# The offsets' convolution of a deformable layer: nine products in one group of 32 rows of PSUM

## The chip, the core and the metric

The kernel runs on one core of a Trainium2 chip. The time is device time in microseconds of one execution of the whole program. Five engines work side by side, each through its own instructions in order, and wait for each other by semaphores: TensorE (PE in the rows, its weight loads PEld), VectorE (DVE), ScalarE (ACT), GpSimd (POOL) and SyncE (SP). PE writes to PSUM, which here is one tensor `ps` of 8 banks with 512 float32 columns in each of 128 rows.

## What is computed

The program has two layers, each a mixing step and a small network on every pixel (FFN) with reduced precision, on 32 images of 96 channels and 48x48 pixels. The change is in the mixing step of the second layer, a deformable 3x3 convolution. For every pixel two ordinary 3x3 convolutions give 18 offsets and 9 masks; each of the nine taps then samples the image at its shifted place, with bilinear weights, and the samples go through a 96x96 product per tap:

```python
offset = _conv(x, offset_w, offset_b)                # 3x3, 96 -> 18 channels
mask = jax.nn.sigmoid(_conv(x, mask_w, mask_b))      # 3x3, 96 -> 9 channels
...
for k in range(K * K):
    i, j = (k // K, k % K)
    dy = offset[:, 2 * k]
    dx = offset[:, 2 * k + 1]
    py = base_y[None, :, None] + i * DIL + dy
    px = base_x[None, None, :] + j * DIL + dx
    samp = _bilinear(x, py, px) * mask[:, k][:, None]
...
x = x + _L1_conv_ref(_ln_c(x), ...)
t = t + _L1_ffn_ref(_ln_t(t), ...)
```

## The kernel before

Pass one (the first 11 ms) runs the first layer's mixer. Pass two, `pass_two`, does everything behind it, and the change is in it alone. An image's 2304 pixels are cut into 6 chunks of 384 (`CH`) and, for the gathers, into 18 tiles of 128. A **period** handles one chunk of each of several images: w counts the periods, and u = 0 to 11 are the twelve places in one, four places for each of its three tiles. Every engine walks over the same list `places` of (w, u) and does what stands at each place, so the order on an engine is the order in the code. Counted semaphores (`p_off`, `p_offs`, ...) join them. Four images stand unrolled in a loop of the program.

What a period does, by role:

- c: the rest of the first layer for one chunk, output product (L1585), its FFN (norm, L1552 first product, L1560 second product, residual), then the norm that makes the input of layer two;
- d: that input, `xn`, is written with a border of zeros into SBUF, and its rows, transposed (L1595), are stored by SP to a table in DRAM, each row with the four corners of a sample;
- q: the offsets' convolution of a chunk, which the change is about;
- tiles: POOL gathers, per tile and tap, 128 rows of 4 corners by indirect DMA (L1497) into one of four ring slots `G`. It waits for a slot until PE has transposed what lay there, and at the start of an image until the indices and the stored rows are there. DVE multiplies the corners by the weights (L1788) and adds them up (L1795, L1802), PE transposes the samples (L1515), ACT copies them out (L1665);
- e: the deformable convolution (L1528, nine products of 96x96 in float32) and the second layer's FFN for a chunk;
- f: the result leaves by DMA.

The norm in front of each FFN is a chain over three engines: a centring product (L1535), ACT's square (L1671), a product with the mean (L1542), ACT's logarithm and exponential (L1676, L1679), DVE's multiplication (L1816). "Norm 3" is the one of e: its centring product is at u = 6, its variance at u = 7.

The **offsets' convolution** of a chunk is nine products (3x3 taps) from `xn` [96 channels, 50 rows, 50 columns] with `w_off` [96, 9, 32], whose 27 used columns are 18 offsets and 9 masks and whose other 5 are zero. Products of float32 run in two passes, each with a record of its own. They stand at u = 6, 7 and 8, one **stage** at each place: stage s takes the taps with column offset s, and its three products (row offset i = 0, 1, 2) go to three groups of 32 rows of bank `BM`, `ps[32 * i:32 * i + 32]`. Each group so holds a third of the sum, over the three stages. At u = 9 ACT adds the bias and copies the 96 rows to `offc` (L1726; the bias is zero outside the first 27 rows). At u = 10 PE turns three tiles of 128 pixels round with `offc` as the stationary side and `sel_off` [96, 27] as the moving one (L1630); `sel_off` has a one wherever row mod 32 equals the column, so this product also adds up the three groups. ACT takes the result apart into `offs` and `sig` (L1732, L1733), and DVE makes positions, indices and weights of them once or twice an image.

On PE the stages stand between other work. At u = 6: a transpose of samples, two first FFN products of c, stage 0, norm 3's centring product. At u = 7: stage 1, norm 3's variance product. At u = 8: four transposes, stage 2, the second FFN product of c (L1560), which DVE's residual (L1831) waits for.

Of the kernel before, what the change touches and what calls it, by code (L numbers as in the profile page):

```python
# [11 lines left out]
ACT = mybir.ActivationFunctionType  # L12
AX = mybir.AxisListType

IMAGES, C, H, W = 32, 96, 48, 48
L = H * W
PH, PW = H + 2, W + 2
CH = 8 * W
NCH = L // CH
P = 128  # L20
# [6 lines left out]
TAPS = 9  # L27
# [399 lines left out]
GS = C // CG  # L427
# [892 lines left out]
def pass_two(nc, ps, S, M, Wt, dram, parity, stages, has, image):  # L1320
# [6 lines left out]
    BM, BN, BV, BH, BT, BW = 0, 1, 2, 3, 5, 7  # L1327
# [7 lines left out]
    def of_c(w):  # L1335

        k, p = divmod(w, NCH)
        r, c = (k + 1, p + 1) if p < LASTP else (k + 2, 0)
        return (r, c) if has(r) else None

    def of_d(w):

        k, p = divmod(w, NCH)
        return (k + 1, p) if has(k + 1) else None

    def of_e(w):

        r, c = divmod(w - 1, NCH)
        return (r, c) if has(r) else None

    def of_f(w):

        r, c = divmod(w - 2, NCH)
        return (r, c) if has(r) else None

    def of_q(w):

        r, c = divmod(w - 1, NCH)
        return (r + 1, c) if has(r + 1) else None

    def of_tile(g):
        r, t = divmod(g, NT)
        return (r, t) if has(r) else None
# [5 lines left out]
    def nth(role, w, first=0):  # L1369

        return sum(role(v) is not None for v in range(first, w))

    def in_stages(role, w):
        return w >= 0 and role(w) is not None
# [70 lines left out]
    with nc.Block() as block:  # L1445
# [60 lines left out]
        def _(pe):  # L1506
            def turn_samples(t, part):

                n = 3 * turned_before(t) + part
                if t >= 1:  # L1510
                    pe.wait_ge(S["p_prod"], 2 * nth(of_tile, t - 1) + min(part, 1) + 1)
                if n >= 2:
                    pe.wait_ge(S["p_cols"], n - 1)
                for k in range(4 * part, min(4 * part + 4, TAPS)):
                    m = pe.transpose(ps[0:C, BT + n % 2, (k % 4) * P:(k % 4 + 1) * P], M["G"][:, slot(t - 1), k, 0:C],  # L1515
                                     ident[:])
                m.then_inc(S["p_tturn"], 1)
# [37 lines left out]
            def second(kind, w, w2, done):  # L1555

                if w >= 0:
                    pe.wait_ge(S["p_quant"], NHID * (turn[kind, w] + 1))
                for j in range(NHID):
                    m = pe.matmul(ps[0:C, BV, 0:CH], w2[:, j, :], hq[:, KIND[kind], j, :], start=(j == 0),  # L1560
                                  stop=(j == NHID - 1))
                m.then_inc(S[done], 1)

            for w, u in places:
                c, d, e, f = of_c(w), of_d(w), of_e(w), of_f(w)
                q = of_q(w) if 6 <= u < 11 else None
                nc_, nd, ne, nf, nq = nth(of_c, w), nth(of_d, w), nth(of_e, w), nth(of_f, w), nth(of_q, w)
                t, sub = TILES * w + u // SUBS, u % SUBS
                if of_tile(t - 1) is not None and sub < 3:
                    turn_samples(t, sub)  # L1570
                if e is not None and u == 3:
                    convolve(w)
                if u == 0 and f is not None:
                    if in_stages(of_e, w - 1):
                        pe.wait_ge(S["p_rs3"], ne)
                    if in_stages(of_c, w - 1):
                        pe.wait_ge(S["p_rs2"], nc_)
                    second("e", w - 1, Wt["w2q"][1], "p_lin3")
                if u == 1 and c is not None:
                    pe.wait_ge(S["p_mix"], nc_ + 1)  # L1580
                    if w % NCH == LASTP:
                        pe.wait_ge(S["p_gate"], next_before(w) + 1)
                    if d is not None:
                        pe.wait_ge(S["p_xn"], nd + 1)
                    pe.matmul(ps[0:C, BM, 0:CH], M["wg"][:], M["mix"][:, part(c[1])], start=True,  # L1585
                              stop=True).then_inc(S["p_proj"], 1)
                if u == 1 and d is not None:

                    pe.wait_ge(S["p_xn"], nd + 1)
                    if ne:  # L1590
                        pe.wait_ge(S["p_xq3"], ne)
                    if nq:
                        pe.wait_ge(S["p_osplit"], nq)
                    for r in range(ROWT):
                        m = pe.transpose(ps[0:PT, BN, r * C:(r + 1) * C], M["xflat"][:, r * PT:(r + 1) * PT],  # L1595
                                         ident[0:C, 0:C])
                    m.then_inc(S["p_turn"], 1)
                if u == 3 and c is not None:
                    norm("1", "p_x1", nc_ + 1, M["x_t"][:, part(c[1])], BM)
                if u == 4 and c is not None:  # L1600
                    variance("1", nc_, M["sq"], ("p_rs2", nc_), ("p_yr3", 0 if f is None else nf + 1))
                if u in (5, 6) and c is not None:
                    hidden("c", w, M["xq"], Wt["w1q"][0], "p_xq1", nc_, u - 5)
                if q is not None and u < 9:
                    stage = u - 6
                    if stage == 0:
                        if d is not None:
                            pe.wait_ge(S["p_pad"], nd + 1)
                        if c is not None:
                            pe.wait_ge(S["p_xq1"], nc_ + 1)  # L1610
                        elif d is not None:
                            pe.wait_ge(S["p_xn"], nd + 1)
                        if nq:
                            pe.wait_ge(S["p_offs"], nq)
                    for i in range(3):
                        m = pe.matmul(ps[GS * i:GS * (i + 1), BM, 0:CH], Wt["w_off"][:, 3 * i + stage, :],  # L1616
                                      M["xn"][:, 8 * q[1] + i:8 * q[1] + i + 8, stage:stage + W],
                                      start=(stage == 0), stop=(stage == 2))
                    if stage == 2:
                        m.then_inc(S["p_off"], 1)  # L1620
                if q is not None and u == 10:
                    pe.wait_ge(S["p_offs"], nq + 1)
                    if e is not None:
                        pe.wait_ge(S["p_xq3"], ne + 1)
                    elif d is not None:
                        pe.wait_ge(S["p_row"], nd + 1)
                    if nq:
                        pe.wait_ge(S["p_osplit"], nq)
                    for r in range(TILES):
                        m = pe.matmul(ps[:, BN, 3 * TAPS * r:3 * TAPS * (r + 1)], M["offc"][:, r * P:(r + 1) * P],  # L1630
                                      Wt["sel_off"][:], start=True, stop=True)
                    m.then_inc(S["p_oturn"], 1)
                if u == 6 and e is not None:
                    norm("3", "p_x3", ne + 1, M["x3"][:, part(e[1])], BN)
                if u == 7 and e is not None:
                    variance("3", ne, M["sq3"], ("p_rs1", 0 if c is None else nc_ + 1),
                             ("p_yr3", 0 if f is None else nf + 1))
                if u == 8 and c is not None:
                    pe.wait_ge(S["p_rs1"], nc_ + 1)
                    if e is not None:  # L1640
                        pe.wait_ge(S["p_rs3"], ne + 1)
                    second("c", w, Wt["w2q"][0], "p_lin1")
                if u in (9, 10) and e is not None:
                    hidden("e", w, M["xq3"], Wt["w1q"][1], "p_xq3", ne, u - 9)
                if u == 10 and c is not None:
                    if q is not None:
                        pe.wait_ge(S["p_offs"], nq + 1)
                    norm("2", "p_x2", nc_ + 1, x2[side(c[0])][:, part(c[1])], BM)
                if u == 11 and c is not None:
                    variance("2", nc_, M["sq"], ("p_yr1", nc_ + 1))  # L1650

        @block.scalar
        def _(act):
# [43 lines left out]
            for w, u in places:  # L1697
# [25 lines left out]
                    rounded("c", w, u - 5)  # L1723
                if q is not None and u == 9:
                    act.wait_ge(S["p_off"], nq + 1)
                    act.activation(M["offc"][:], ps[0:C, BM, 0:CH], ACT.Identity,  # L1726
                                   bias=Wt["off_bias"][:]).then_inc(S["p_offs"], 1)
                if q is not None and u == 10:
                    act.wait_ge(S["p_oturn"], nq + 1)
                    turned = ps[:, BN, 0:TILES * 3 * TAPS].rearrange("p (t o) -> p t o", o=3 * TAPS)  # L1730
# [215 lines left out]
```

## Time and profile before

| | us |
|---|---|
| median of three runs | 19291.65 |
| lowest and highest | 19254.77, 19301.43 |
| the profiled execution | 19284.18 |
| its span (first to last instruction) | 19282.4 |
| pass two in it, first gather to last | 8064 |

The page gives the busy share of each engine over the whole span, and the granted clock of TensorE in slices; the two passes share neither their work nor their limits, so pass two is read by itself. A group of instructions stands as line, engine, operation and tiles, with busy time, mean time of one, and then the idle time of the engine just before such an instruction and what ended it. "Issue" there means that the engine waited for nothing that the profile shows, "remote" that a semaphore ended the wait and the profile doesn't see whose. Matmul records have a modelled end, so when a product was really done is read from who waits for it.

### The profile page before, as it was taken

The page shows a single profiled execution, that of the slowest core. Times are in us where ns is not written, and L with a number is a line of the kernel's source. Part 1 is how long each engine was busy: PE and PEld are TensorE (multiplying, and loading weights), DVE is VectorE, ACT ScalarE, POOL GpSimd, SP SyncE. Part 2 cuts the span into 40 slices and gives each one's busy share as a digit, 9 for nine tenths or more (in the row PEclk, how much of TensorE's full clock was granted, in tenths as well). Part 3 has the DMA queues.
Part 4 walks back from the last instruction along what each step waited for, and adds up shares of the span by engine and source line. Part 5 has one row for each costly group of instructions (what it writes and reads, how often), then busy time and mean ns, then how long its engine had stood idle before and what let it go on. Part 6 is the DMA issues. An engine that isn't in the chain of part 4 may idle for free. (4 is left out here: it accounts for less than half of the span.)

```text
span 19282.4 us, 180335 instructions
## 1 busy us (share of the span) xinstructions
PE 14439.1 (75%) x51055; PEld 6870.1 (36%) x51055; DVE 14217.1 (74%) x16313; ACT 9040.7 (47%) x16414; POOL 12840.4 (67%) x9604
## 2 busy tenths in 40 slices
PE   7878777787878777787777467776776777767775
PEld 3433333333333333333333223333333333333332
DVE  5787887878788887878788556676666667666666
ACT  4555555555555555555554334343443434434333
POOL 3666666666666666666666467777777777777777
PEclk8889888898989888888988766666666666666666
DMA  2333333333333333333333345555555555555554
GB/s 60 89 91 91 92 88 94 89 89 90 88 93 90 90 91 89 91 88 90 89 91 90 85 132 159 153 160 152 157 154 149 156 151 159 155 158 150 152 157 130
DMA packets 1294617, 2228.69 MB, mean 116 GB/s; under 512 B 712841, under 2 KB 756125, under 8 KB 1281629
## 3 DMA queue, kind: packets, MB, share of 16 engines
q1 hardware_dynamic: 893022, 1086.35, 21.9%
q0 software_dynamic: 368640, 1076.24, 19.3%
q10 hardware_dynamic: 32256, 56.64, 1.0%
q8 instruction: 454, 7.44, 0.2%
q14 instruction: 245, 2.01, 0.0%
HBM read 1493.27 MB, written 271.92 MB: 92 GB/s over the span
## 5 line engine op out<-in xcount | busy, mean ns | idle before, releaser
L1497 POOL DMA_INDIRECT G<-corners,idx x5184 | 6055.7, 1168 | 2249.9 <-issue 1661.5
L1271 POOL TENSOR_TENSOR hc<-h,crep 128x768 f32<-128x768 f32 x2304 | 4181.1, 1816 | 3651.6 <-DVE h L1071 2254.7
L710 PE MATMUL ps<-hc,sel 128*96 128x512 f32 (+1 forms) x9216 | 3921.2, 554 | 654.9 <-POOL hc L1271 498.9
L1055 DVE TENSOR_TENSOR ps<-dxr,ps 128x768 f32<-128x768 f32 x2304 | 2187.5, 949 | 1524.6 <-PE ps L699 1437.7
L1071 DVE TENSOR_TENSOR_SCAN h<-decay,carry,ps 128x768 f32<-128x768 f32 x1536 | 2776.8, 1808 | 215.8 <-ACT decay L893 154.8
L710 PEld LDWEIGHTS ps<-hc,sel 128*96 128x96 f32 x9216 | 1534.1, 182 | 2589.8 <-issue 1753.3
L1788 DVE TENSOR_TENSOR G<-G,ps 128x1536 f32<-128x1536 f32 (+1 forms) x1152 | 2237.3, 1943 | 217.5 <-DMA G<-corners,idx 183.2
L893 ACT ACTIVATE decay<-dtr,a_neg 128x768 f32<-128x768 f32 x2304 | 2120.6, 926 | 262.1 <-DVE h L1071 241.9
L699 PE MATMUL ps<-bq,pick 96*128 96x512 bf16 (+1 forms) x4608 | 1257.4, 358 | 1215.3 <-DVE h L1071 903.4
L1528 PE MATMUL ps<-cols_t,w_def 96*96 96x384 f32 x3456 | 1445.5, 583 | 347.8 <-ACT prow L1716 187.2
L790 PE MATMUL ps<-xcp,w_local 96*96 96x384 f32 x3456 | 1527.6, 566 | 3.3 <-ACT local_c L965 1.4
L1515 PE MATMUL ps<-ident,G 128*96 128x128 f32 x5184 | 1227.4, 365 | 225.5 <-PEq L162 146.8
L1071 DVE TENSOR_TENSOR_SCAN h<-decay,ps 128x768 f32<-128x768 f32 x768 | 1341.4, 1747 | 60.5 <-ACT decay L893 34.1
L1671 ACT ACTIVATE sq<-ps 96x384 f32<-96x384 f32 x576 | 282.0, 490 | 2348.9 <-PE ps L1535 1567.2
L1816 DVE TENSOR_TENSOR xq<-ps,rs 96x384 fp8e5<-96x384 f32 x384 | 212.4, 553 | 1451.3 <-ACT rs L1679 1041.8
L901 ACT ACTIVATE carry<-h 128x1 f32<-128x1 f32 x1536 | 304.3, 198 | 2085.9 <-DVE h L1071 1985.4
L1542 PE MATMUL ps<-sq,mean 96*96 96x384 f32 x1152 | 798.5, 790 | 635.6 <-ACT sq L1671 489.5
L740 PE MATMUL ps<-xnp,w_conv 97*96 97x384 f32 x3456 | 1246.8, 497 | 4.7 <-ACT x_in L930 2.5
L1795 DVE TENSOR_TENSOR G<-G 128x768 f32<-128x768 f32 (+1 forms) x1152 | 1190.3, 1047 | 1.1
L1515 PEld LDWEIGHTS ps<-ident,G 128*96 128x96 f32 x5184 | 883.0, 174 | 800.0 <-issue 633.2
L1665 ACT ACTIVATE cols_t<-ps 96x512 f32<-96x512 f32 (+1 forms) x1728 | 828.6, 480 | 706.5 <-PE ps L1515 313.0
L699 PEld LDWEIGHTS ps<-bq,pick 96*128 96x128 bf16 x4608 | 384.6, 103 | 1993.6 <-DVE h L1071 1135.4
(217 smaller groups left out, 22823.9 us busy)
## 6 DMA issues: line engine op xcount, KB each, us to landing
crep<-c_rows SPq DMA_DIRECT2D x3072, 96.0 KB
dtr<-rel SPq DMA_DIRECT2D x2304, 96.0 KB
dxr<-mag SPq DMA_DIRECT2D x2304, 96.0 KB
corners<-prow SPq DMA_DIRECT2D x1536, 72.0 KB
G<-corners,idx POOLq DMA_INDIRECT x5184
x_in<-in_x SPq DMA_DIRECT2D x32, 864.0 KB
local_all<-local_c ACTq DMA_DIRECT2D x192, 144.0 KB
sim<-sorted_rows SPq DMA_DIRECT2D x32, 864.0 KB, 5.9
```

What stands on the lines that cost most here:

```text
L699: m = pe.matmul(wide(bank_of(("step", s)), P)[:, a:b], Wt["pick"][:, ng, :], bq[:, q % 2, a:b], start=True, stop=True)
L710: m = pe.matmul(wide(BY, C)[:, a:b], Wt["sel"][:, cg, :], hc[:, v % HC, a:b], start=(v % ROUND == 0), stop=(v % ROUND == ROUND - 1))
L740: m = pe.matmul(ps[0:C, BV, 0:CH], Wt["w_conv"][:, t, :], xn[0:C + 1, 8 * c + t // 3:8 * c + t // 3 + 8, t % 3:t % 3 + W], start=(t == 0), ...
L790: m = pe.matmul(ps[0:C, BV, 0:CH], Wt["w_local"][:, t, :], xpad[:, 8 * c + t // 3:8 * c + t // 3 + 8, t % 3:t % 3 + W], start=(t == 0), st ...
L893: act.activation(decay[:, s % 3, :], dtr[:, q % 2, cg, :], ACT.Exp, scale=Wt["a_neg"][:, direction(q)[0], ng, cg:cg + 1]).then_inc(S["s_de ...
L1055: dve.tensor_tensor(drive, dxr[:, q % 2, cg, :], drive, ALU.mult).then_inc(S["s_drive"], 1)
L1071: dve.tensor_tensor_scan(along(h[:, v % HR, :], k), along(decay[:, v % 3, :], k), along(wide(bank_of(("step", v)), P), k), first, ALU.mult ...
L1271: pool.tensor_tensor(hc[:, s % HC, :], h[:, s % HR, :], crep[:, g % CRING, :], ALU.mult).then_inc(S["s_weighted"], 1)
L1497: pool.indirect_dma_start(M["G"][:, slot(g), k, :], None, dram["tables"][side(r)], bass.IndirectOffsetOnAxis(M["idx"][side(r)][:, t, k:k + ...
L1515: m = pe.transpose(ps[0:C, BT + n % 2, (k % 4) * P:(k % 4 + 1) * P], M["G"][:, slot(t - 1), k, 0:C], ident[:])
L1528: m = pe.matmul(ps[0:C, BN, 0:CH], Wt["w_def"][:, k, :], M["cols"][:, of_e(w)[1] % 2, k, :], start=(k == 0), stop=(k == TAPS - 1))
L1788: dve.tensor_tensor(rows, rows, by.to_broadcast([P, (k1 - k0) * CORNERS, C]), ALU.mult).then_inc(S["p_mul"], 1)
```

## The change

All three products of a stage now write the same 32 rows, `ps[0:32]`, and the nine products of the three stages are one sum, begun by the first and ended by the ninth. ACT copies 32 rows, and the turning products read 32 rows of `offc` and `sel_off`, whose first 32 rows are an identity. Sizes in SBUF, places, semaphores and the order on every engine are as before. In the built program a product of L1616 has a tile of 128x32 of TensorE's array at column 0, 32 or 64 before and at column 0 now; a product of L1630 has the whole array, 128x128, before and a tile of 32x128 now.

```diff
                     for i in range(3):
-                        m = pe.matmul(ps[GS * i:GS * (i + 1), BM, 0:CH], Wt["w_off"][:, 3 * i + stage, :],
+                        m = pe.matmul(ps[0:GS, BM, 0:CH], Wt["w_off"][:, 3 * i + stage, :],
                                       M["xn"][:, 8 * q[1] + i:8 * q[1] + i + 8, stage:stage + W],
-                                      start=(stage == 0), stop=(stage == 2))
+                                      start=(stage == 0 and i == 0), stop=(stage == 2 and i == 2))
...
                     for r in range(TILES):
-                        m = pe.matmul(ps[:, BN, 3 * TAPS * r:3 * TAPS * (r + 1)], M["offc"][:, r * P:(r + 1) * P],
-                                      Wt["sel_off"][:], start=True, stop=True)
+                        m = pe.matmul(ps[:, BN, 3 * TAPS * r:3 * TAPS * (r + 1)], M["offc"][0:GS, r * P:(r + 1) * P],
+                                      Wt["sel_off"][0:GS], start=True, stop=True)
...
                     act.wait_ge(S["p_off"], nq + 1)
-                    act.activation(M["offc"][:], ps[0:C, BM, 0:CH], ACT.Identity,
-                                   bias=Wt["off_bias"][:]).then_inc(S["p_offs"], 1)
+                    act.activation(M["offc"][0:GS], ps[0:GS, BM, 0:CH], ACT.Identity,
+                                   bias=Wt["off_bias"][0:GS]).then_inc(S["p_offs"], 1)
```

`GS` is 32, `C` 96, `TILES` 3, `TAPS` 9, `W` 48.

## Rows read from the trace of the kernel before

**Rows 1.** The page: busy time, share of the span and instructions of each engine.
```profile
PE 14439.1 (75%) x51055; PEld 6870.1 (36%) x51055; DVE 14217.1 (74%) x16313; ACT 9040.7 (47%) x16414; POOL 12840.4 (67%) x9604
```
**Rows 2.** Windows: pass two, its busy sums, granted clock, DMA share, GB/s.
```profile
11179.00:19243.00 8064.00, 5723.21 (x18736) 2694.87 (x18736) 5410.87 (x7744) 3171.20 (x7074) 6055.71 (x5184) 0.67 0.54 154
```
**Rows 3.** Groups by line: POOL's gathers; DVE's multiplications (from the page).
```profile
L1497 POOL DMA_INDIRECT G<-corners,idx x5184 | 6055.7, 1168 | 2249.9 <-issue 1661.5 <-DMA corners<-prow 390.1 <-PE ps L1515 161.9
...
L1788 DVE TENSOR_TENSOR G<-G,ps 128x1536 f32<-128x1536 f32 (+1 forms) x1152 | 2237.3, 1943 | 217.5 <-DMA G<-corners,idx 183.2
```
**Rows 4.** Waits of POOL in pass two: total, times, longest.
```profile
POOL G L1497 <- DMA corners<-prow: 390.1, 19, 242.2
POOL G L1497 <- PE ps L1515: 145.0, 63, 11.2
```
**Rows 5.** Timeline of a middle period: start, length, operation, count, idle before.
```profile
15008.74 0.15 PEld L1616 LDWEIGHTS ps<-xn,w_off 96*32 96x32 f32 x6 [0.17 <-issue]
15008.74 0.85 PE L1616 MATMUL ps<-xn,w_off 96*32 96x384 f32 x6
...
15011.01 1.59 PE L1535 MATMUL ps<-x,centring 96*96 96x384 f32 x2 [1.43 <-DVE x L1811]
...
15012.54 1.50 PE L1616 MATMUL ps<-xn,w_off 96*32 96x384 f32 x6
15012.65 0.49 ACT L1671 ACTIVATE sq<-ps 96x384 f32<-96x384 f32 x1 [3.30 <-PE ps L1535]
...
15013.97 1.60 PE L1542 MATMUL ps<-sq,mean 96*96 96x384 f32 x2
...
15016.35 1.50 PE L1616 MATMUL ps<-xn,w_off 96*32 96x384 f32 x6
...
15016.77 0.55 DVE L1816 TENSOR_TENSOR xq<-ps,rs 96x384 fp8e5<-96x384 f32 x1 [2.76 <-ACT rs L1679]
...
15018.12 1.16 PE L1560 MATMUL ps<-hq,w2q 128*96 128x384 fp8e5 x3 [0.27 <-ACT hq L1693]
...
15019.84 0.32 DVE L1831 TENSOR_SCALAR z<-y,b2q 96x384 f16<-96x384 f16 x1 [0.86 <-issue]
```
**Rows 6.** Windows in that period; the third number from the end is the clock.
```profile
15008.80:15009.50 0.70, 0.70 (x7) 0.09 (x6) 0.70 (x2) 0.54 (x2) 0.58 (x1) 1.00 0.86 235
15012.60:15013.90 1.30, 1.30 (x7) 0.13 (x6) 1.30 (x4) 0.49 (x1) 1.00 (x2) 0.50 0.26 57
15020.20:15021.20 1.00, 0.19 (x2) 0.00 (x0) 1.00 (x2) 1.00 (x3) 0.69 (x2) 1.00 0.40 128
```
**Rows 7.** Timeline: first period's three stages together; L1528's nine products at full clock.
```profile
11086.67 4.06 PE L1616 MATMUL ps<-xn,w_off 96*32 96x384 f32 x18
...
15034.71 6.02 PE L1528 MATMUL ps<-cols_t,w_def 96*96 96x384 f32 x18 [0.94 <-issue]
```
**Rows 8.** The stages' records: by line (min/median/max); by form in pass two.
```profile
L1616 PE MATMUL ps<-xn,w_off x3456: 485/846/851, 11086.7 to 19035.5; 96*32 96x384 f32 x192
...
L1616 PE MATMUL ps<-xn,w_off 96*32 96x384 f32 x3438 | 774.8, 769 | 0.0
```
**Rows 9.** By form in pass two: centring products of norm 2 and 3; ACT's copy.
```profile
L1686 ACT ACTIVATE h<-ps 128x384 f16<-128x384 f32 x1122 | 516.6, 491 | 226.6 <-issue 101.1 <-PE ps L1552 79.3 <-remote 42.5
...
L1535 PE MATMUL ps<-x,centring 96*96 96x384 f32 x750 | 512.7, 781 | 195.1 <-DVE x L1811 124.9 <-issue 70.0
```
**Rows 10.** L1630 and ACT behind it: first period, a middle one, waits in pass two.
```profile
11092.91 1.48 PE L1630 MATMUL ps<-sel_off,offc 96*128 96x27 f32 x6 [1.04 <-ACT offc L1726]
...
11094.42 0.22 ACT L1732 ACTIVATE offs<-ps 128x54 f32<-128x54 f32 x1 [1.57 <-PE ps L1630]
...
15021.31 0.85 PE L1630 MATMUL ps<-sel_off,offc 96*128 96x27 f32 x6 [0.92 <-issue]
...
15025.21 0.22 ACT L1732 ACTIVATE offs<-ps 128x54 f32<-128x54 f32 x1 [3.31 <-remote]
...
ACT offs L1732 <- remote: 413.0, 142, 3.5
```

## The prediction

> **What bounds the kernel now.** I began with the page's shares: PE 75%, DVE 74%, POOL 67%, none full [rows 1]. The change sits in pass two alone, so the next view is the sum over that stretch, from the first gather to the last: 8064 us, with POOL busy 6056, PE 5723, DVE 5411, and the granted TensorE clock at 0.67 [rows 2]. It holds 32 images of 6 periods, so a period is 8064 / 192 = 42.0 us.
>
> Two loops of nearly equal speed share this stretch. The first is POOL, which only issues gathers: 5184 of 1168 ns, and before nearly every one a small gap that its row puts down to issue, 1661.5 us in all [rows 3]. 6056 + 1661 is 7717 us of 8064; its real waits are the rest, 390.1 us on the stored table rows, which includes 242 us before pass two's first gather, and 145.0 on PE for a free ring slot [rows 4]. The second loop is the consumer: DVE, PE and ACT hand each chunk back and forth. Its only wait for POOL is DVE's wait for a landed gather, and the row of the first multiplication has that at 217.5 us in all [rows 3]. So the consumer is held by itself for 8064 - 217 = 7847 us, 97% of the stretch. POOL looks fuller, but four ring slots let it run ahead; where the consumer gets slower, POOL waits for slots, and the stretch gets longer. A microsecond added to the consumer's chain in each period is therefore 192 us, less the 217 us that the consumer now spends waiting.
>
> Then one period in order of time [rows 5], to see whether the convolution lies on that chain. Stage 0 ends, PE waits 1.43 us for DVE's x, and norm 3 follows. Stage 1 begins at 15012.54, and ACT's square, which the variance product waits for, ends at 15013.14; but the variance starts only at 15013.97, right behind stage 1. The reader sees PE as the late one here. After it DVE stands idle 2.76 us until ACT's rs comes, and multiplies xq. Stage 2 ends at about 15017.85, the second FFN product starts 0.27 us later, and DVE then idles 0.86 us for its result. So stages 1 and 2 are on the chain with a cover of 0.27 us, and stage 0 lies behind a wait of about 1.4 us.
>
> **What the change costs, part by part.**
> The convolution: each stage now sends three products of 96x32, each in two passes over 384 columns, to three groups of 32 columns that run at once. Six records take 1.50 us at half clock and 0.85 at full [rows 5, 6]; that is two pass times, not six. Afterwards they go to one group, and run one behind another as the nine products of L1528 do: six pass times in place of two, four more per stage. A pass time at half clock is 0.64 us: the first period's three stages, back to back, are six groups in 4.06 us, of which some 0.2 is the tail of the last. At full clock L1528 makes 18 passes in 6.02 us, 0.334 each [rows 7]. So a stage costs 4 x 0.64 = 2.57 us more at half clock, 4 x 0.334 = 1.34 at full. The records' mean of 769 ns lies between 485 (full) and 846 (half) [rows 8]: (769 - 485) / (846 - 485) = 79% at half. A stage costs 0.79 x 2.57 + 0.21 x 1.34 = 2.31, three cost 6.93 us a period.
>
> What hides some of it: the wait before norm 3 takes up part of stage 0. L1535's row has 195.1 us over 375 products, two a period, so 1.04 us a period [rows 9]. Before the second FFN product 0.27 is hidden [rows 5]. And the clock: in the period shown it is full again at 15020.2 [rows 6], and stage 2, moved to 15018.92 to 15022.8 by stage 1's 2.57, would have much of its length behind that point. At full clock it takes 6 x 0.334 = 2.0 instead of 3.86. I have one period for this, and count a third of stage 2's saving, 0.6 us. The chain gets 6.93 - 1.04 - 0.27 - 0.6 = 5.0 us a period.
>
> Against the price of 2.57, the Trainium skill ("TensorE: Matmul & The Clock Gate", Part 3) reports three packed column tiles at 2.38 times the speed of unpacked ones, not 3. By it a stage would go from 1.43 to 3.40 us at half clock, a rise of 1.97, and the forecast would be about 300 us lower. The row of 4.06 us for 18 records shows the three running wholly at once here, so the sum keeps six pass times.
>
> ACT's offc on 32 rows instead of 96: nothing, since ACT's time does not follow the rows (0.49 us for 96x384 in [rows 5], 491 ns for 128x384 in [rows 9]). The offsets' transposing products (L1630) read 32 rows instead of 96 and change from the whole array to a tile of 32 rows. The modelled passes don't depend on rows, so I count zero; but this place hides something. In the period shown its passes are modelled from 15021.31 to 15022.16, yet ACT, which waits for nothing else, starts offs at 15025.21, after 3.31 us idle. In the first period, before any gather runs, ACT follows at once: 11092.91 + 1.48, then 11094.42. Over pass two this wait is 413.0 us, 2.15 a period [rows 10]. Something that comes with the gathers stalls these products, and they are on the consumer's chain. Reading a third of the rows may end the stall (-413 us) or leave it; a loss from the other tile shape is bounded by the nearest change of shape, the start of the 32-column products, whose weight load comes 0.17 us after the last [rows 5]: two such, 0.34 x 192 = 65 us. The row says nothing on why it stalls, and I leave it as it is.
>
> The Trainium skill ("TensorEngine Tiling (Array Packing)", Key Properties) has it that a change of tiling mode, not of tile, drains TensorE. By that rule L1630 gains two drains a period that it does not have now; the 0.17 us above is what the existing ones show.
>
> No wait is added or moved; POOL, SP and DVE run the same instructions, and PE issues as many in the same order.
>
> **Sum.** 192 x 5.0 = 964 us; less the 217 us in which the consumer waited for gathers and no longer will, 746. On the profiled execution's 19284.2 that is 20030; it lies 7.5 us below the median of the runs, so 20040 us. With no early return of the clock it is 192 x 5.6 - 217 = +862, 20150; with all of stage 2 at full clock 192 x 3.8 - 217 = +512, 19800. That is this case's own range: 19800 to 20200.
>
> **Rivals.**
> The stall of L1630 goes with the other 64 rows. For it: it comes only with gathers running, and fewer rows read are fewer places to collide. Against: nothing in the rows ties it to rows. It gives 20040 - 413 = 19630, or somewhat more if part stays.
>
> The clock comes back sooner. PE works without a gap from 15011.0 to 15017.8 already, at half clock, and that speaks against; for it, the added passes have no tails between them, and under L1528 the clock is full in the period shown. The Trainium skill's clock gate page ("TensorE: Matmul & The Clock Gate", Part 1) says that activity releases the throttle. With stages 1 and 2 at full clock each takes 2.0 in place of 1.43, so 2 x 0.57 - 0.27 = 0.9 us, 170 us in all, and the idle 217 eats most: 19300 to 19500.
>
> Faster than before: the same mechanism taken further, full clock for the whole middle of the period. Norm 3 (1.59), variance (1.60) and the second FFN product (1.16) are on the chain at half clock; at full each loses 0.5 to 0.65, together 1.8. The period gains 1.8 - 0.9 = 0.9 us, 175 us: 19100. It decides from the point where the clock is full before stage 1 begins. Against it: the 1.43 us wait before norm 3, behind which the clock is at half, stays for the most part.
>
> POOL hides it all, as its load of 96% suggests: 19290 to 19340. The 217 us of gather waits speak against.
>
> That the change does not do what it says would need the three products to run one after another now; 1.50 us for six records rules that out.
>
> **Chances.** The forecast 0.50; L1630's stall gone 0.22; the sooner clock 0.15; faster by the clock 0.06; hidden by POOL 0.05; above 20200 0.02. A measurement of this kernel can tell about 0.3% (58 us) from no change. Faster 0.06; same 0.09 (hidden, and a quarter of the sooner clock); slower 0.85. The range leaves out faster, hidden, half of the sooner clock and the top: 19400 to 20200.
>
> **What would show each step.** In the changed kernel's profile: six records of a stage 0.64 apart (half) or 0.33 (full), 3.9 us a stage and not 1.5; the variance product still right behind stage 1; DVE's idle time before xq and z longer by what PE lost; POOL's waits on PE for ring slots up from 145 to many hundreds of us, and DVE's gather waits near zero. If offs no longer waits "remote", L1630's stall has gone. If the clock in pass two is well above 0.67, the clock rival holds. The forecast is wrong if the period grows by less than 3 us although each stage grows by 2.3.

## The result, and the profile after

| | before | after |
|---|---|---|
| median, us | 19290.23 (8 runs) | 19493.72 (7 runs) |
| lowest and highest | 19254.77, 19307.04 | 19452.81, 19516.65 |
| the profiled execution | 19284.18 | 19441.23 |
| its span | 19282.4 | 19439.4 |
| granted clock, mean over the span | 0.790 | 0.828 |

The ratio is 1.0102, with a 95% interval of 1.009 to 1.0115: the changed kernel is slower, by some 203 us. That lies inside the stated range, but the forecast was a loss of 750, and the range reaches down there only because it takes in half of the rival "the clock comes back sooner"; this case's own range, 19800 to 20200, was missed. Three rows of the page of after answer to [rows 1] and [rows 3], the first of them with the engines:

```profile
PE 14701.0 (76%) x51055; PEld 6908.4 (36%) x51055; DVE 14211.2 (73%) x16313; ACT 9031.7 (46%) x16414; POOL 12798.3 (66%) x9604
...
L1497 POOL DMA_INDIRECT G<-corners,idx x5184 | 6021.6, 1162 | 2470.8 <-issue 1645.8
...
L1788 DVE TENSOR_TENSOR G<-G,ps 128x1536 f32<-128x1536 f32 (+1 forms) x1152 | 2237.0, 1943 | 93.5 <-DMA G<-corners,idx 87.2
```

PE is busy only 262 us more, where six pass times in place of two at an unchanged clock would be five times as much (192 x 6.93 = 1331). DVE's wait for gathers fell from 217.5 to 93.5 us. POOL's idle time rose from 2249.9 to 2470.8, that is 221 us, in part because it now waits longer for ring slots and for stored rows; the waits of after over pass two:

```profile
POOL G L1497 <- DMA corners<-prow: 479.9, 23, 255.5
POOL G L1497 <- PE ps L1515: 242.8, 82, 11.3
```

Why PE gained so little work is seen in the granted clock. The windows view of after, over the stretch of [rows 2] and a little more (the third number from the end is the clock):

```profile
11179.00:19400.00 8221.00, 5984.13 (x18714) 2735.09 (x18714) 5403.59 (x7738) 3162.05 (x7069) 6008.19 (x5171) 0.76 0.53 151
```

0.76 now, 0.67 before [rows 2]. The stages' own records say it more sharply, by line (minimum, median, maximum), then by form in pass two:

```profile
L1616 PE MATMUL ps<-xn,w_off x3456: 483/485/850, 11056.0 to 19196.1; 96*32 96x384 f32 x192
```
```profile
L1616 PE MATMUL ps<-xn,w_off 96*32 96x384 f32 x3366 | 1539.9, 605 | 0.0
```

The median went from 846 to 485 ns [rows 8], the mean from 769 to 605. By the prediction's own formula (605 - 485) / (850 - 485) = 33% of the records are at half clock, where 79% were.

So most periods of after are of one of two kinds. The timeline of one at full clock:

```profile
13710.97 2.12 PE L1616 MATMUL ps<-xn,w_off 96*32 96x384 f32 x6
...
13713.24 0.89 PE L1535 MATMUL ps<-x,centring 96*96 96x384 f32 x2 [0.15 <-DVE x L1811]
...
13714.06 2.12 PE L1616 MATMUL ps<-xn,w_off 96*32 96x384 f32 x6
...
13716.11 0.89 PE L1542 MATMUL ps<-sq,mean 96*96 96x384 f32 x2
...
13717.37 2.12 PE L1616 MATMUL ps<-xn,w_off 96*32 96x384 f32 x6
...
13718.20 0.55 DVE L1816 TENSOR_TENSOR xq<-ps,rs 96x384 fp8e5<-96x384 f32 x1 [2.03 <-ACT rs L1679]
...
13719.55 0.66 PE L1560 MATMUL ps<-hq,w2q 128*96 128x384 fp8e5 x3
...
13725.32 0.22 ACT L1732 ACTIVATE offs<-ps 128x54 f32<-128x54 f32 x1 [3.06 <-remote]
```

And of one at half clock:

```profile
13629.41 3.06 PE L1616 MATMUL ps<-xn,w_off 96*32 96x384 f32 x6
...
13632.40 1.59 PE L1535 MATMUL ps<-x,centring 96*96 96x384 f32 x2
...
13633.92 4.05 PE L1616 MATMUL ps<-xn,w_off 96*32 96x384 f32 x6
...
13637.91 1.59 PE L1542 MATMUL ps<-sq,mean 96*96 96x384 f32 x2
...
13640.28 4.00 PE L1616 MATMUL ps<-xn,w_off 96*32 96x384 f32 x6
...
13640.70 0.55 DVE L1816 TENSOR_TENSOR xq<-ps,rs 96x384 fp8e5<-96x384 f32 x1 [6.09 <-issue]
...
13644.22 0.69 PE L1560 MATMUL ps<-hq,w2q 128*96 128x384 fp8e5 x3
```

A stage takes 2.12 us in the first and about 4.05 in the second, against 0.85 and 1.50 in [rows 5]; norm 3's centring product starts without the wait of 1.43 us; DVE waits 2.03 or 6.09 us for xq, and 2.76 in [rows 5]. The windows of after put a clock to stage 1 of either period:

```profile
13714.20:13715.80 1.60, 1.60 (x6) 0.43 (x4) 1.60 (x6) 0.45 (x1) 1.30 (x2) 1.00 0.06 16
...
13635.20:13638.50 3.30, 3.30 (x6) 0.93 (x5) 0.00 (x0) 0.00 (x0) 2.69 (x3) 0.50 0.53 146
```

How often each kind comes I worked out from the starts in the traces. For the 185 periods from the fourth to the last but four, "path" is the time from the first record of stage 0 to the second FFN product (L1560), "period" that to the next stage 0, and the last three columns are the share of periods with full clock as stages 0, 1 and 2 begin:

```
          path  period   path under 9   9 to 13        over 13         full clock at stage
                         periods, mean  periods, mean  periods, mean   0    1    2
before    9.16  41.96     22,  8.00     163,  9.32       0            .62  .00  .07
after    10.92  42.94    105,  8.57      23, 11.87      57, 14.87     .77  .60  .72
```

Before, 163 of 185 paths take 9.3 us in the mean. After, more than half take 8.6, less than that, and 57 of 185 take 14.9, which is 5.6 more. Of the 105 short paths 103 have all three stages begin at full clock; of the 57 long ones 53 have stages 1 and 2 begin at half. The mean path is 1.76 us longer, the mean period 0.98; 192 x 0.98 = 188 us.

### The profile page after: what moved, and what is told of

Read it like the earlier page. It is cut to its first block and busy times, and to the rows that moved or that the text cites. A ratio compares the mean times of both kernels' runs of the same rounds, so it can differ in the third digit from the quotient of the medians.

```text
span 19439.4 us, 180335 instructions
## 1 busy us (share of the span) xinstructions
PE 14701.0 (76%) x51055; PEld 6908.4 (36%) x51055; DVE 14211.2 (73%) x16313; ACT 9031.7 (46%) x16414; POOL 12798.3 (66%) x9604
## 5 line engine op out<-in xcount | busy, mean ns | idle before, releaser
L1497 POOL DMA_INDIRECT G<-corners,idx x5184 | 6021.6, 1162 | 2470.8 <-issue 1645.8
L1788 DVE TENSOR_TENSOR G<-G,ps 128x1536 f32<-128x1536 f32 (+1 forms) x1152 | 2237.0, 1943 | 93.5 <-DMA G<-corners,idx 87.2
L1528 PE MATMUL ps<-cols_t,w_def 96*96 96x384 f32 x3456 | 1423.0, 576 | 437.7 <-ACT prow L1716 292.9
L1616 PE MATMUL ps<-xn,w_off 96*32 96x384 f32 x3456 | 1581.1, 605 | 0.0
L1515 PE MATMUL ps<-ident,G 128*96 128x128 f32 x5184 | 1085.1, 330 | 232.5 <-PEq L162 137.5
L1542 PE MATMUL ps<-sq,mean 96*96 96x384 f32 x1152 | 689.9, 690 | 656.0 <-ACT sq L1671 452.7
```

Of the source, the lines that this page charges most:

```text
L1497: pool.indirect_dma_start(M["G"][:, slot(g), k, :], None, dram["tables"][side(r)], bass.IndirectOffsetOnAxis(M["idx"][side(r)][:, t, k:k + ...
L1528: m = pe.matmul(ps[0:C, BN, 0:CH], Wt["w_def"][:, k, :], M["cols"][:, of_e(w)[1] % 2, k, :], start=(k == 0), stop=(k == TAPS - 1))
L1616: m = pe.matmul(ps[0:GS, BM, 0:CH], Wt["w_off"][:, 3 * i + stage, :], M["xn"][:, 8 * q[1] + i:8 * q[1] + i + 8, stage:stage + W], start=(s ...
L1788: dve.tensor_tensor(rows, rows, by.to_broadcast([P, (k1 - k0) * CORNERS, C]), ALU.mult).then_inc(S["p_mul"], 1)
```

## The experiments

The theory after the result: each part of the change costs what the rows say, but the added passes bring the clock back earlier. Its rivals: the turning products on 32 rows gain or lose something, which hides the convolution's price; or POOL's pace hides most of the loss. The ratio is always against the kernel before, run on the same chip beside it. The chips differ by about 1% (medians of the kernel before: 19079, 19242 and 19126 us in the three sets), so single rows of two sets are compared only where the difference is large. With nine taps the kernel before has one trace, that of [rows 1] to [rows 10], from the chip of the first result.

**The turning products alone.** Two kernels: the changed one with L1630 reading all 96 rows, the upper 64 set to zero once; and the kernel before with L1630 on 32 rows, which leaves out the other two thirds of the sum. The edit of the first:

```diff
                     for r in range(TILES):
-                        m = pe.matmul(ps[:, BN, 3 * TAPS * r:3 * TAPS * (r + 1)], M["offc"][0:GS, r * P:(r + 1) * P],
-                                      Wt["sel_off"][0:GS], start=True, stop=True)
+                        m = pe.matmul(ps[:, BN, 3 * TAPS * r:3 * TAPS * (r + 1)], M["offc"][:, r * P:(r + 1) * P],
+                                      Wt["sel_off"][:], start=True, stop=True)
```

> The changed convolution (nine products in one group), but the turning products L1630 read all 96 rows of offc and sel_off again, rows 32 to 95 of offc being zero from a memset ahead of pass two. Clock theory: the small cost of the change comes from the clock, not from L1630, so this is as the changed kernel, 150 to 260 us over before, and the median record of L1616 is at full clock (485 ns). Turn theory (the rival): the 32-row tile gave back part of L1630's stall, so this is slower than the changed kernel, by up to 400 us.

> The kernel before, with three groups, but L1630 reads only rows 0 to 31 of offc and sel_off; the kernel leaves out the sums of the other two groups, so the offsets lack two thirds of their sum. Clock theory: within 60 us of before, ACT's wait before offs stays near 413 us. Turn theory: 100 to 400 us faster than before, ACT's wait before offs well under 300 us.

Measured: 19358.84 us, 1.0144 [1.0128, 1.0161], for the changed kernel on 96 rows; the changed kernel itself has 1.0102 [1.009, 1.0115] in the first result and, repeated in the second set, 1.0126 [1.01, 1.0152]. The second interval overlaps that of 96 rows, the first doesn't, so that 32 rows give back some tens of us isn't excluded. The kernel before on 32 rows: 19084.13, 1.0001 [0.9992, 1.0011]. ACT's waits for L1630 in pass two, in this last kernel, in the changed one, and in the changed one on 96 rows:

```profile
ACT offs L1732 <- remote: 275.4, 98, 6.1
```
```profile
ACT offs L1732 <- remote: 343.2, 104, 14.5
```
```profile
ACT offs L1733 <- remote: 312.4, 97, 5.3
```

[rows 10] has 413.0. The stall is there on 32 rows as on 96, and in the changed kernel it is no longer with 96 rows than with 32. In the kernel before it came down to 275.4, which the turn theory had (under 300), while the time stayed level, as the clock theory had it. DVE's waits for gathers are 494.5 us in that run, so a gain of the consumer could have gone there unseen; the rival by which the stall goes is out by the changed kernel, and the tile's other shape costs nothing that these runs can tell.

**One part of the convolution at a time.** Stage 0 alone in one group, stages 1 and 2 in three as before; and the reverse. The group of product i is chosen by the stage (here for the first of the two; the flags that begin and end each group's sum follow, and L1630 reads 96 rows in both):

```diff
                     for i in range(3):
-                        m = pe.matmul(ps[0:GS, BM, 0:CH], Wt["w_off"][:, 3 * i + stage, :],
+                        g = 0 if stage in (0,) else i
+                        m = pe.matmul(ps[GS * g:GS * (g + 1), BM, 0:CH], Wt["w_off"][:, 3 * i + stage, :],
                                       M["xn"][:, 8 * q[1] + i:8 * q[1] + i + 8, stage:stage + W],
...
```

> Stage 0's three products all in group 0, stages 1 and 2 in three groups as before. Clock theory: most of stage 0's added passes lie in the 1.43 us wait before norm 3, and the denser work lifts the clock for stage 1, the variance product and stage 2, so that the kernel is faster than before by 50 to 300 us, with more of stages 1 and 2 at full clock than 0 and 7%. If the clock does not follow: 0 to 190 us slower (at half clock 2.57 less 0.44 in 4 of 10 periods). If POOL hides all of it: the same.

> Stage 0 in three groups as before, stages 1 and 2 all in group 0. Clock theory: stage 1 begins at half clock as before, since nothing ahead of it has changed, and pays 2.57 us; the clock comes back in stage 2 at the earliest. 350 to 700 us slower than before, so more than the whole change costs. Plain sum without a change of the clock: 2 x 2.31 - 0.27 = 4.3 us a period, 192 x 4.3 - 217 = 620 us slower. If POOL hides all of it: the same.

Measured: stage 0 alone 19108.68, 1.0018 [1.0008, 1.0028]; stages 1 and 2 alone 19521.47, 1.0231 [1.0213, 1.0248]. Stage 0 alone is 29 us slower, where the clock theory had it 50 to 300 us faster. Stages 1 and 2 alone are 442 us slower, as that theory had it: the part costs more than the whole change. The timeline of the second kernel shows why:

```profile
13653.05 0.84 PE L1618 MATMUL ps<-xn,w_off 96*32 96x384 f32 x6
13655.32 1.60 PE L1535 MATMUL ps<-x,centring 96*96 96x384 f32 x2 [1.43 <-DVE x L1813]
13656.85 4.05 PE L1618 MATMUL ps<-xn,w_off 96*32 96x384 f32 x6
13660.83 1.60 PE L1542 MATMUL ps<-sq,mean 96*96 96x384 f32 x2
...
13663.21 4.05 PE L1618 MATMUL ps<-xn,w_off 96*32 96x384 f32 x6
```

Stage 0 is short, the wait of 1.43 us stands, and stage 1 then runs at half clock: in all of the 185 periods, and stage 2 in 84% of them. The path is 12.76 us, 3.60 more than before. With stage 0 in one group as well it is 1.76 more. So the longer stage 0, of whose added 1.7 us the wait before norm 3 takes 0.9, is what lets stages 1 and 2 run at full clock in 60 and 72% of the periods. Alone it brings them to 34 and 42%, and the path to 9.57 us.

**Work added on PE, to raise the clock without a change of the convolution.** Ahead of stage 0, two products that nobody reads, into rows of a bank that lie free, put into the kernel before, the changed one, and the one with stage 0 alone in one group:

```diff
+                if u == 5 and c is not None and of_q(w) is not None:
+                    for _ in range(2):
+                        pe.matmul(ps[C:P, BV, 0:CH], Wt["w_off"][:, 0, :],
+                                  Wt["w_def"][:].rearrange("p a b -> p (a b)")[:, 0:CH], start=True, stop=True)
```

> The kernel before, with two products of constants (w_off by w_def, 32 columns, into rows 96 to 127 of bank BV that nobody reads) that PE runs at place u = 5, where it waits for xq of the first layer's FFN: 4 passes, 1.34 us at full clock, 2.57 at half, ahead of a wait of 1.37. Clock theory: the clock stays full further into stages 0 to 2; stage 1 begins at full clock in 3 of 10 periods or more (before: none), and the kernel is 50 to 250 us faster although PE does more. Without an effect of the clock: the same to 100 us slower.

> The changed kernel with the same two constant products at u = 5. Clock theory: stage 1 begins at full clock in 80% or more of the periods (after: 60%), and the kernel is 100 to 250 us faster than the changed one, about the time of before. Without an effect of the clock: the same to 150 us slower than the changed one.

> Stage 0's products in one group, stages 1 and 2 in three, and the two constant products at u = 5. Clock theory: the middle of most periods at full clock with the short stages, 100 to 300 us faster than before, held there by POOL's own pace (its gathers and issue gaps make 7.6 ms of pass two's 8.06). Without an effect of the clock: 30 to 200 us slower than before.

> The changed kernel, unchanged, on the same chip as the next three. Both theories: 150 to 300 us over before.

Measured, in this order: 0.9996 [0.9982, 1.0011]; 1.011 [1.0085, 1.0135]; 0.9983 [0.9969, 0.9997]; the changed kernel again, 1.0126 [1.01, 1.0152]. The clock did follow the work, if not as far as expected in the changed kernel. The stages' records by form, of the kernel before with the two products, and of the changed kernel with them:

```profile
L1620 PE MATMUL ps<-xn,w_off 96*32 96x384 f32 x3354 | 694.8, 709 | 0.0
```
```profile
L1620 PE MATMUL ps<-xn,w_off 96*32 96x384 f32 x3384 | 1436.5, 568 | 0.0
```

709 ns in place of 769, with stage 1 at full clock in 35% of the periods and not in none; 568 in place of 605, with stage 1 at full clock in 73% (80% or more was expected). PE had more to do, and the same products ran faster. In the first kernel the wait ahead of norm 3 is as long as before (0.94 us in the mean, 0.99 before), so an end of that wait isn't needed for it. But the time didn't follow the clock: 5, 21 and 37 us were gained where at least 50, 100 and 100 were expected. The path of the first kernel is 0.70 us shorter than before, which would be 134 us, and the run is level; its row of DVE's gather waits, and that of the third kernel, point to where that went:

```profile
L1792 DVE TENSOR_TENSOR G<-G,ps 128x1536 f32<-128x1536 f32 (+1 forms) x1152 | 2238.2, 1944 | 503.8 <-DMA G<-corners,idx 458.5
```
```profile
L1794 DVE TENSOR_TENSOR G<-G,ps 128x1536 f32<-128x1536 f32 (+1 forms) x1152 | 2238.4, 1944 | 676.0 <-DMA G<-corners,idx 596.5
```

217.5 us before [rows 3], and 504 and 676 here, as if DVE came sooner and waited for the gather. With nine taps that is not shown, though: the row of before is from another chip, and the kernel before with L1630 on 32 rows, whose path (9.13 us) and time are those of before, has 494.5 as well. The next four kernels, traced on one chip, bear on it.

**POOL's pace.** The same four convolutions with the ninth tap's gathers left out, so that POOL and the DMA queue have a ninth less to do, and DVE, PE and ACT as much as before (the counts that DVE waits for follow):

```diff
-                for k in range(TAPS):
+                for k in range(TAPS - 1):
                     pool.indirect_dma_start(M["G"][:, slot(g), k, :], None, dram["tables"][side(r)],
```

> The kernel before without the gathers of the ninth tap: POOL issues 8 per tile and not 9, and that tap's samples are zero throughout (the ring is set to zero once). POOL's own work in pass two falls by a ninth, from 7.6 to 6.8 ms, so that it no longer keeps pace with anything. If the consumer sets the time by itself as now: 100 to 250 us faster than before, what DVE's gather waits were. If POOL sets it: 500 us or more faster.

> The changed kernel without the ninth tap's gathers. If a part of the change's price was hidden behind POOL: 300 to 450 us slower than before_8, the whole delay of the second FFN product (1.8 to 2.0 us a period by the traces with nine taps), where the changed kernel was 200 to 240 over before. If nothing was hidden: 200 to 240 us over before_8.

> The kernel before with the two constant products at u = 5, without the ninth tap's gathers. If the clock's gain was real and POOL's pace hid it: 100 to 200 us faster than before_8 (0.7 us a period at the second FFN product with nine taps, more behind it). If the gain is none: the same as before_8.

> Stage 0 in one group and the two constant products, without the ninth tap's gathers. If POOL hid the gain: 100 to 350 us faster than before_8. If not: 30 to 50 us faster, as with nine taps.

Measured, against the kernel before with nine taps: the kernel before 18600.93 us, 0.9726 [0.9706, 0.9745]; the changed one 18816.8, 0.9832 [0.9812, 0.9853]; the kernel before with the two products 18530.11, 0.9691 [0.967, 0.9711]; stage 0 alone in one group, with them, 18462.81, 0.9648 [0.9628, 0.9669]. Of the first I had expected 100 to 250 us if the consumer sets the time by itself, and 500 or more if POOL does; it is 525. That speaks against the prediction's picture of a consumer that holds itself for 97% of the stretch. Its groups by line, POOL's gathers and DVE's multiplications:

```profile
L1498 POOL DMA_INDIRECT G<-corners,idx x4608 | 5500.5, 1194 | 2101.8 <-issue 1467.3 <-DMA corners<-prow 490.6 <-PE ps L1516 99.3
...
L1789 DVE TENSOR_TENSOR G<-G,ps 128x1536 f32<-128x1536 f32 (+1 forms) x1152 | 2236.4, 1942 | 43.9 <-DMA G<-corners,idx 43.9
```

The waits that go are 174 us (217.5 to 43.9), and three times as much is gained. The rest is not DVE's own work, whose multiplications take 1942 ns each and took 1943. DVE's waits for the others shrink as well, the longest, for ACT's rs ahead of xq, from 1026.8 to 841.2 us. Why PE and ACT come sooner these runs don't tell; the clock is hardly better, 0.69 against 0.67 (windows from 11300 to 18400 us).

With eight taps, gains of the consumer arrive that didn't with nine: the two products bring 71 us (5 with nine; 100 to 200 were expected), and stage 0 alone with them 138 (37 with nine). That is not the whole gain: the paths of the three are 9.26, 8.24 and 7.66 us, which would be 196 and 307 us, and DVE's gather waits rise from the 43.9 above:

```profile
L1793 DVE TENSOR_TENSOR G<-G,ps 128x1536 f32<-128x1536 f32 (+1 forms) x1152 | 2237.1, 1943 | 261.2 <-DMA G<-corners,idx 218.9
```
```profile
L1795 DVE TENSOR_TENSOR G<-G,ps 128x1536 f32<-128x1536 f32 (+1 forms) x1152 | 2237.3, 1943 | 367.1 <-DMA G<-corners,idx 290.7
```

On one chip, then, a shorter path does turn in part into waits for gathers. The loss of the changed kernel is 216 us with eight taps, and with nine it was 203 at first and 216 in the second set. By the expectation that is the case in which POOL had hidden nothing; but the path also grew less here, 1.36 us and not 1.76, and the period by 1.39, all of it.

## Why the prediction was wrong, point by point

**The failed step is the clock's term of the sum:** the stages were priced at "79% at half", 2.31 us a stage, and "the clock" was given 0.6 us for an early return in stage 2 alone. Measured, a third of the records is at half. The stages' mean lengths, from the traces, are 1.12, 1.50 and 1.45 us before and 2.80, 2.88 and 2.58 after: 4.19 us more a period, not 6.93. And the clock also shortened what stands between the stages on the chain (norm 3's centring product by 0.44 us, the variance by 0.48, the transposes by 0.28) by 1.20 us, which the sum had nowhere. The chain grew by 4.19 - 1.23 - 1.20 = 1.76 us, not by 5.0, where 1.23 is what the covers took. What made the clock so different is stage 0: with the same long stages 1 and 2 and a short stage 0, stage 1 is at half clock in all periods.

**What the sum had right.** The price at each clock: 4.05 - 1.50 = 2.55 us a stage at half (2.57 forecast), 2.12 - 0.85 = 1.27 at full (1.34). By the estimate from the Trainium skill ("TensorE: Matmul & The Clock Gate", Part 3), which has a speed-up of 2.38 for three packed column tiles, it was to be 1.97 at half. The rows here give 4.05 / 1.50 = 2.7 and 2.12 / 0.85 = 2.5, so the three tiles overlap better than that here. The covers: 1.04 and 0.27 were forecast, 1.31 in all, and 1.23 measured; the mean wait ahead of norm 3 fell from 0.99 to 0.08 us. The variance product stands right behind stage 1 in both timelines. ACT's offc and L1630's rows were to cost nothing: offc takes 555 ns on 32 rows and took 567 on 96, and L1630 alone on 32 rows is at 1.0001. That a change of tiling mode drains TensorE, as the Trainium skill has it ("TensorEngine Tiling (Array Packing)", Key Properties), costs no time that this run shows.

**From the chain to the time.** 192 us for each us, less the gather waits that go: 192 x 1.76 = 338, less 217.5 - 93.5 = 124, is 214, and 203 were measured. With stages 1 and 2 alone in one group it is 192 x 3.60 = 691 less 196 (DVE's gather waits fall to 21.7 us there, on another chip), 495, and 442 were measured. In the repeat of the changed kernel it is 192 x 2.00 less 107, 277, for 216, and with eight taps, on one chip, 192 x 1.36 less 5, 256, for 216. So the conversion is 5 to 28% too high for these losses, and that all of the 217 us would go was too much. For gains it doesn't hold: with eight taps a third to a half of them arrives. The changed kernel with the two products does not fit it either: its path is 0.95 us longer than before, 182 us, its gather waits are 401.0 us, which would make 366, and 195 were measured. The consumer "held by itself 97%" was a wrong reading of a small wait. As I read the runs, the two loops go at nearly the same pace, and a wait of 217 us says only that POOL is as a rule a little ahead. That POOL's waits for ring slots would rise to "many hundreds of us" is not so either: 242.8, and 161.9 in [rows 3].

**The rivals.** "The clock comes back sooner" had 0.15 and 19300 to 19500, and 19494 lies in it; its mechanism is the one that the runs show. It was priced with every period at full clock, 0.9 us more; in truth the full periods have a path of 8.6 us, 0.75 shorter than most of before, as the rival "faster by the clock" had it (0.9 us), and the 31% at half clock pay 5.6. A mixture was none of the cases. I had spoken against the rival with a row of one period, in which PE works from 15011.0 at half clock without a gap. But in that period stage 0 is at full clock [rows 6], and the fall comes behind it, while PE waits 1.43 us for norm 3, in the very wait that the sum let vanish as a cover. The windows over that wait, in the kernel before:

```profile
15009.50:15010.20 0.70, 0.09 (x3) 0.00 (x0) 0.70 (x2) 0.00 (x0) 0.52 (x1) 0.67 0.40 99
15010.20:15011.00 0.80, 0.00 (x0) 0.00 (x0) 0.80 (x3) 0.00 (x0) 0.80 (x1) 0.50 0.61 200
```

PE is idle, and the clock goes from full to 0.50. I took the cover's time and left the clock as if the wait were still there. Of the 115 periods in which stage 0 starts at full clock, before, 81 lose it in that wait, 20 within the stage, the others by the end of norm 3's centring product, and no stage 1 has it. That the wait's end alone brings the clock back wasn't tried, and the two added products raised it with the wait in place; what the runs show is that more work on PE around stage 0 does so. That agrees with the Trainium skill ("TensorE: Matmul & The Clock Gate", Part 1), by which activity releases the throttle: stage 1 at full clock in none of the periods, and in 35% with two products more.

**L1630's stall** stays (343 us); "it goes" had 0.22, the largest chance among the rivals. "Hidden by POOL": 0.78 of the 1.76 us don't reach the period, and the gather waits that go make 0.65 of them (124 / 192); with eight taps, where few such waits are left, none is hidden (path 1.36 us longer, period 1.39).

## What to carry to other kernels

Where an engine gets more work, price that work at both levels of the clock, and ask of each wait that the work fills whether the clock fell in it: a wait that vanishes gives its own time and may give the clock as well. Before a gain is multiplied by the number of periods, see how nearly the other loop keeps pace, since a loss may come through for the larger part (here 0.98 of 1.76 us a period, with eight taps all of it) while a gain becomes in good part a wait of the neighbour. No version here that computes the whole beats the kernel before by more than a shade: stage 0 alone in one group, with two products for the clock, is at 0.9983 [0.9969, 0.9997].

## What was not expected of the hardware

Two products more on PE made the same 18 records of a convolution 60 ns shorter each (769 to 709), and cost nothing in time (0.9996). Leaving out one gather in nine brought 525 us, 2.7%, three times DVE's waits for gathers that went with it. And behind L1630 ACT starts offs 0.7 to 2.1 us later than the modelled end of its passes, in the mean over the 185 periods of each kernel with nine taps, whether it reads 96 rows or 32, but only 0.03 us later in the first period, where no gather runs [rows 10]; why is open.
